# One maximum instead of a minimum and a maximum in GpSimd's 7168 hidden-layer instructions

## The chip, the cores and the metric

The kernel runs on one core of a Trainium2 chip. The metric is the device time of one execution in microseconds (us), smaller being better. The engines are called by the names that the profile uses: PE (matmul), PEld (the loading of PE's weights), DVE (VectorE), ACT (ScalarE), POOL (GpSimd), and SP (SyncE, which here only issues DMAs).

## The reference

Four graph layers run one after the other on 64 independent graphs of 128 nodes with 128 features each. Each layer ends in a residual addition and a layer norm. Nearly all the time goes to the fourth, which computes a small network for each of the 128 x 128 edges of every graph:

```python
hi = jnp.einsum('bsh,hk->bsk', x, W1[:H])
hj = jnp.einsum('bsh,hk->bsk', x, W1[H:])
h = jax.nn.relu(hi[:, :, None, :] + hj[:, None, :, :] + b1)   # one hidden vector per edge (i, j)
y = jnp.einsum('bijk,kl->bijl', h, W2) + b2
y = _layernorm(y, gamma, beta)
out = jnp.einsum('bij,bijh->bih', adj, y)
```

## The kernel before

The first three layers run in groups of four graphs as a software pipeline over all engines; they fill roughly the first 350 us. The rest is the **edge stage**, and the change lies in it alone.

In the edge stage the features `k` lie on the partitions. For a graph, `a = hi + b1` and `b = hj` are 128 x 128 tiles in `ab` (two buffers, loaded from DRAM by SP). For a target node `j` the hidden tile is `relu(a + b_j)` over all 128 source nodes, where `b_j` is one column, that is one number per partition. The kernel uses `relu(a + b_j) = max(a, -b_j) + b_j`. GpSimd makes only `max(a, -b_j)`, with `-b_j` as a pointer to a column of `ab`; what the missing `b_j` contributes after the second matmul is a bias row that was computed ahead (`c_kept`, loaded in pieces into `cb`) and is added by one wide matmul per bank (L552).

The target nodes of a graph are handled in 8 chunks of J = 16. Of each 16, GpSimd makes 14 hidden tiles (`hidden`, L840 to L848) and ScalarE the other 2 as a true relu (`relus`, L712). So GpSimd has 112 such instructions per graph and 7168 in all. They go out in pieces of 8 and 6; `hid` has room for HR = 4 pieces, and ahead of each piece GpSimd waits for the matmuls that read the piece four before it (`s_z`).

PE multiplies each hidden tile by the centred weights (L559, the bias first, L552) into PSUM, 4 target nodes to a bank, in a ring of two chunks (`edge_chunks`). It waits for the hidden piece (`s_hid`) and for DVE to have used up what the bank held (`s_acc`). ACT squares and sums each of the 16 results of a chunk (`squares`, L722, two instructions each), takes the root (`deviation`, L730), and makes two hidden tiles. DVE inverts (L1074), weighs by the adjacency (L1079) and adds the 16 results into an accumulator (L1102). Once per graph, after its seventh piece, GpSimd also scales and adds the residual for the graph before (`scale`, L853 and L855), and ACT takes one more root (L735).

Order is the order of the code on each engine, with semaphores between them; no scheduler takes part. All loops over graphs are hardware loops.

Of the kernel before, what the change touches and what calls it, by code (L numbers as in the profile page):

```python
# [24 lines left out]
ALU = mybir.AluOpType  # L25
# [7 lines left out]
def graph_layers_kernel(nc, x, adj, w0, b0, w1, a1, w2, b2, e_w1, e_b1, e_w2, e_b2, e_gamma, e_beta, out):  # L33
# [15 lines left out]
    HR = 4  # L49
# [3 lines left out]
    PJ = J - AJ  # L53
    AR = 4
    HALF = 4
    BIG = 3.0e38

    with ExitStack() as ctx:
        def sb(name, shape, dt=F32):
            return ctx.enter_context(nc.sbuf_tensor(name, shape, dt))  # L60
# [35 lines left out]
        hid = sb("hid", [P, HR, PIECE, P])  # L96
# [35 lines left out]
        ab = sb("ab", [P, 2, 2, P])  # L132
# [643 lines left out]
        def _(pool):  # L776
# [64 lines left out]
            def hidden(b, buf, h, first):  # L841
                if not (first and h < HR):
                    pool.wait_ge(s_z, (b * PIECES + h - HR + 1) * (PIECE // BANK))
                    pool.sem_inc(s_pturn)  # L844
                for m in range(PIECE if h % PER == 0 else PIECE - AJ):
                    j = h * PIECE + m
                    last = nc.gpsimd.tensor_scalar(hid[:, h % HR, m, :], ab[:, buf, 0, :], BIG, ab[:, buf, 1, j:j + 1],  # L847
                                                   ALU.min, ALU.max)  # L848
                last.then_inc(s_hid, 1)

            def scale(b):
# [9 lines left out]
            def edge_graph(b, half, buf):  # L861
                pool.wait_ge(s_ab2[buf], half * 32 + 32)
                pool.sem_inc(s_pturn)
                for h in range(PIECES):
                    hidden(b, buf, h, False)
                    if h == SCALE_AT:
                        scale(b - 1)
# [3 lines left out]
            for h in range(PER):  # L871
                hidden(0, 0, h, True)
# [3 lines left out]
            for h in range(PER, HR):  # L876
                hidden(0, 0, h, True)
# [272 lines left out]
```

## Time and profile before

| | |
|---|---|
| median of 3 runs | 2935.89 us (2927.40 to 2939.18) |
| the profiled execution, its own time | 2926.47 us |
| its span, first to last instruction | 2924.6 us |
| busy share of the span | ACT 95%, POOL 93%, PE 90%, DVE 90% |
| mean granted clock of PE | 0.99 of full speed |

Share of busy time is the time in which an instruction of an engine is in flight. Instructions on an engine can overlap, so the mean duration of one (366 ns for the hidden tile) is longer than the distance from one start to the next. Where four engines are busy nine tenths of the time, the share doesn't say which one sets the pace; what has to be found is who never waits.

### The profile page before, as it was taken

The page shows a single profiled execution, that of the slowest core. Times are in us where ns is not written, and L with a number is a line of the kernel's source. Part 1 is how long each engine was busy: PE and PEld are TensorE (multiplying, and loading weights), DVE is VectorE, ACT ScalarE, POOL GpSimd, SP SyncE. Part 2 cuts the span into 40 slices and gives each one's busy share as a digit, 9 for nine tenths or more (in the row PEclk, how much of TensorE's full clock was granted, in tenths as well). Part 3 has the DMA queues.
Part 4 walks back from the last instruction along what each step waited for, and adds up shares of the span by engine and source line. Part 5 has one row for each costly group of instructions (what it writes and reads, how often), then busy time and mean ns, then how long its engine had stood idle before and what let it go on. Part 6 is the DMA issues. An engine that isn't in the chain of part 4 may idle for free.

```text
span 2924.6 us, 101287 instructions
## 1 busy us (share of the span) xinstructions
PE 2636.2 (90%) x20130; PEld 2403.7 (82%) x20130; DVE 2644.2 (90%) x10517; ACT 2790.5 (95%) x18627; POOL 2716.0 (93%) x7515
## 2 busy tenths in 40 slices
PE   5888699999999999999999999999999999999997
PEld 4776488888888888888888888888888888888887
DVE  4878389999999999999999999999999999999998
ACT  3888599999999999999999999999999999999998
POOL 2556599999999999999999999999999999999998
PEclk9999899999999999999999999999999999999999
DMA  3343200000000000000000000000000000000000
GB/s 95 111 123 104 61 18 8 5 8 8 8 8 8 5 8 8 8 8 8 6 7 8 8 8 8 7 6 8 8 8 8 8 6 8 8 8 8 8 5 7
DMA packets 117243, 56.31 MB, mean 19 GB/s; under 512 B 32064, under 2 KB 115520, under 8 KB 117056
## 3 DMA queue, kind: packets, MB, share of 16 engines
q1 hardware_dynamic: 117056, 54.69, 6.9%
q14 instruction: 176, 1.44, 0.2%
q8 instruction: 11, 0.18, 0.0%
HBM read 35.78 MB, written 18.87 MB: 19 GB/s over the span
## 4 chain that ended last, share of the span: by engine, by line
POOL 74%; issue 12%; ACT 7%; PE 4%; DVE 1%; POOLq 1%; DMA 0%; SPq 0%; ACTq 0%; DVEq 0%
POOL hid L847 73%; ACT y L588 2%; ACT junk L722 1%; PE psum L400 1%; POOL fin L853 1%; ACT att L625 1%; PE psum L487 1%; DVE acc L1102 1%; POOLq L844 0%; PE psum L520 0%; PE psum L446 0%; ACT supp L655 0%; DMA rowB<-in_L_gnn_b_dram 0%; ACT crest L579 0%; ACT adjT L579 0%
## 5 line engine op out<-in xcount | busy, mean ns | idle before, releaser
L847 POOL TENSOR_SCALAR hid<-ab 128x128 f32<-128x128 f32 x7168 | 2481.5, 366 | 0.0
L1102 DVE SCALAR_TENSOR_TENSOR acc<-psum,wt,acc 128x128 f32<-128x128 f32 x8064 | 2154.3, 337 | 53.9
L722 ACT ACTIVATE junk<-psum 128x128 f32<-128x128 f32 x8192 | 2161.2, 384 | 7.9 <-PE psum L559 1.5
L722 ACT ACTIVATION_READ_ACCUMULATOR junk<-psum 128x1 f32 x8192 | 2042.5, 317 | 0.0
L559 PEld LDWEIGHTS psum<-w2c,hid 128*128 128x128 f32 x14336 | 1930.2, 192 | 70.6
L559 PE MATMUL psum<-w2c,hid 128*128 128x128 f32 x14336 | 1933.1, 275 | 0.0
L552 PE MATMUL psum<-cb,ones 128*128 128x512 bf16 x2048 | 782.1, 382 | 191.0 <-POOL hid L847 125.1
L712 ACT ACTIVATE hida<-ab 128x128 f32 (+1 forms) x1024 | 513.2, 514 | 0.0
L552 PEld LDWEIGHTS psum<-cb,ones 128*128 128x128 bf16 x2048 | 202.7, 99 | 297.6 <-DVE acc L1102 285.3
L559 PE MATMUL psum<-w2c,hida 128*128 128x128 f32 x2048 | 312.4, 275 | 0.0
L559 PEld LDWEIGHTS psum<-w2c,hida 128*128 128x128 f32 x2048 | 269.8, 192 | 0.1
L730 ACT ACTIVATE sd<-ss,eps_c 128x16 f32<-128x16 f32 x512 | 207.8, 406 | 0.1
L1074 DVE RECIPROCAL rs<-sd 128x16 f32<-128x16 f32 x512 | 127.6, 249 | 78.7 <-ACT sd L730 73.7
L1079 DVE TENSOR_TENSOR wt<-rs,adj_all 128x16 f32<-128x16 f32 x512 | 134.8, 263 | 0.2 <-issue 0.2
L788 POOL TENSOR_TENSOR lnrs<-lnve,half_c 128x4 f32<-128x4 f32 x48 | 48.7, 1015 | 70.4 <-DVE lnve L942 70.4
L588 ACT ACTIVATE y<-y,lnrs 128x128 f32<-128x128 f32 x192 | 79.2, 497 | 10.0 <-POOL lnrs L790 10.0
L1091 DVE TENSOR_SCALAR acc<-psum,wt 128x128 f32<-128x128 f32 x128 | 44.2, 346 | 18.3 <-DVE wt L1079 18.2
L795 POOL TENSOR_TENSOR dtmp<-dtmp,half_c 128x4 f32<-128x4 f32 x16 | 16.1, 1009 | 41.7 <-DVE dtmp L960 41.7
L400 PE MATMUL psum<-ident,y 128*128 128x128 f32 x192 | 31.5, 290 | 22.4 <-ACT y L588 22.4
L814 POOL CAST c<-crest 128x512 bf16<-128x512 f32 x16 | 10.0, 627 | 44.1 <-DMA c_kept<-c 24.3
L1011 DVE SCALAR_TENSOR_TENSOR y<-psum,y 128x512 f32<-128x512 f32 x16 | 11.1, 691 | 41.7 <-POOL y L800 41.7
L400 PEld LDWEIGHTS psum<-ident,y 128*128 128x128 f32 x192 | 22.0, 146 | 28.1 <-ACT y L588 28.1
(124 smaller groups left out, 1203.9 us busy)
## 6 DMA issues: line engine op xcount, KB each, us to landing
cb<-c_kept SPq DMA_DIRECT2D x512, 10.5 KB
c_kept<-c SPq DMA_DIRECT2D x48, 128.0 KB, 3.0
xq<-in_x_dram SPq DMA_DIRECT2D x16, 256.0 KB, 2.8
adjq<-in_adj_dram SPq DMA_DIRECT2D x16, 256.0 KB, 2.9
x_all<-in_x_dram SPq DMA_DIRECT2D x16, 256.0 KB, 3.4
adj_all<-in_adj_dram SPq DMA_DIRECT2D x16, 256.0 KB, 3.8
adjr<-in_adj_dram SPq DMA_DIRECT2D x16, 256.0 KB, 2.8
a_kept<-ats SPq DMA_DIRECT2D x16, 256.0 KB, 2.4
```

Source lines behind the costliest of these rows:

```text
L400: last = nc.tensor.transpose(bank[k][:, g * P:(g + 1) * P], source[:, g, :], ident[:, :])
L552: nc.tensor.matmul(z_of(c, k * BANK, BANK), ones16[:, :], cb[:, c % CR, k * BANK * P:(k + 1) * BANK * P], start=True, stop=False, skip_gro ...
L559: last = nc.tensor.matmul(z_of(c, m), made, w2c[:, :], start=False, stop=(m == (k + 1) * BANK - 1), skip_group_check=True)
L588: last = nc.scalar.activation(y[:, g, :], y[:, g, :], ACT.Identity, bias=lnrs[k][:, 1, g:g + 1], scale=lnrs[k][:, 0, g:g + 1])
L712: last = nc.scalar.activation(hida[:, i % AR, m, :], a_of[:, bass.ds(buf * (2 * P), P)], ACT.Relu, bias=a_of[:, bass.ds(at + (P + i * J + ...
L722: last = nc.scalar.activation(junk[:, slot * J + m, :], z_of(c, m), ACT.Square, accum_out=ss[:, slot, m:m + 1])
L730: nc.scalar.activation(sd[:, slot, :], ss[:, slot, :], ACT.Sqrt, bias=eps_c[:, 0:1], scale=1.0 / P)\
L788: nc.gpsimd.tensor_tensor(lnrs[k][:, 0, :], lnve[k][:, :], half_c[:, :], ALU.pow).then_inc(s_pw[k], 1)
L847: last = nc.gpsimd.tensor_scalar(hid[:, h % HR, m, :], ab[:, buf, 0, :], BIG, ab[:, buf, 1, j:j + 1], ALU.min, ALU.max)
L1074: nc.vector.reciprocal(rs[:, slot, :], sd[:, slot, :]).then_inc(s_inv, 1)
L1079: nc.vector.tensor_tensor(wt[:, slot, :], rs[:, slot, :], adj_all[:, bass.ds(b, 1), c * J:(c + 1) * J].rearrange("p g j -> p (g j)"), ALU. ...
L1102: nc.vector.scalar_tensor_tensor(out=a, in0=z_of(c, m), scalar=wt[:, slot, m:m + 1], in1=before, op0=ALU.mult, op1=ALU.add).then_inc(s_acc, 1)
```

## The change

The instruction `tensor_scalar` of GpSimd took the tile through two operations, `min` with the immediate 3.0e38 and then `max` with the pointer. Now it takes it through one, `max` with the pointer, and the second operation is left empty (`None`). No value here comes near the constant, so the same is computed. The number of instructions, their order on every engine, their tiles and their semaphores stay as they are; the constant is no longer defined.

```diff
     HALF = 4
-    BIG = 3.0e38
...
                 for m in range(PIECE if h % PER == 0 else PIECE - AJ):
                     j = h * PIECE + m
-                    last = nc.gpsimd.tensor_scalar(hid[:, h % HR, m, :], ab[:, buf, 0, :], BIG, ab[:, buf, 1, j:j + 1],
-                                                   ALU.min, ALU.max)
+                    last = nc.gpsimd.tensor_scalar(hid[:, h % HR, m, :], ab[:, buf, 0, :], ab[:, buf, 1, j:j + 1], None,
+                                                   ALU.max)
                 last.then_inc(s_hid, 1)
```

## Rows read from the trace of the kernel before

**Rows 1.** The page: busy time, and the chain of work that ended last, by engine and line

```profile
PE 2636.2 (90%) x20130; PEld 2403.7 (82%) x20130; DVE 2644.2 (90%) x10517; ACT 2790.5 (95%) x18627; POOL 2716.0 (93%) x7515
...
POOL 74%; issue 12%; ACT 7%; PE 4%; DVE 1%; POOLq 1%; DMA 0%; SPq 0%; ACTq 0%; DVEq 0%
```

**Rows 2.** Busy time by stretches (columns as in the first row)

```profile
core 0: us, PE busy (x) PEld busy (x) DVE busy (x) ACT busy (x) POOL busy (x), PEclk, DMA share, GB/s
...
1000.00:1500.00 500.00, 463.91 (x3616) 429.03 (x3614) 472.92 (x1873) 498.69 (x3532) 497.60 (x1432) 1.00 0.03 7
```

**Rows 3.** Who waited for whom, 500 to 2900 us (total us, times, longest)

```profile
PEld psum L552 <- DVE acc L1102: 273.7, 543, 0.9
PE psum L552 <- POOL hid L847: 112.3, 330, 0.8
...
DVE rs L1074 <- ACT sd L730: 57.5, 223, 0.8
...
POOL fin L855 <- POOL fin L853: 11.3, 61, 0.2
ACT junk L722 <- PE psum L559: 0.2, 1, 0.2
```

**Rows 4.** POOL in order of time, at two neighbouring graphs' `scale` (start, us, what)

```profile
1011.73 4.84 POOL L847 TENSOR_SCALAR hid<-ab 128x128 f32<-128x128 f32 x14
1016.53 0.46 POOL L853 TENSOR_TENSOR fin<-fin,gammaB 128x128 f32<-128x128 f32 x1
1017.17 0.46 POOL L855 TENSOR_TENSOR fin<-fin,x_all 128x128 f32<-128x128 f32 x1 [0.18 <-POOL fin L853]
1017.61 0.72 POOL L847 TENSOR_SCALAR hid<-ab 128x128 f32<-128x128 f32 x2
...
1056.37 0.46 POOL L853 TENSOR_TENSOR fin<-fin,gammaB 128x128 f32<-128x128 f32 x1
```

**Rows 5.** ACT in order of time: the seam of two chunks, one chunk later, then a stall

```profile
1013.61 0.52 ACT L712 ACTIVATE hida<-ab 128x128 f32 x1
1013.90 0.40 ACT L722 ACTIVATE junk<-psum 128x128 f32<-128x128 f32 x1
...
1018.80 0.40 ACT L722 ACTIVATE junk<-psum 128x128 f32<-128x128 f32 x1
...
1020.70 0.40 ACT L722 ACTIVATION_READ_ACCUMULATOR junk<-psum 128x1 f32 x1
1021.15 0.28 ACT L722 ACTIVATE junk<-psum 128x128 f32<-128x128 f32 x1
```

**Rows 6.** ACT in order of time: the seam with the extra root, once per graph

```profile
1003.46 0.53 ACT L712 ACTIVATE hida<-ab 128x128 f32 x1
1003.75 0.42 ACT L735 ACTIVATE fsd<-fmv,eps_c 128x1 f32<-128x1 f32 x1
1004.24 0.28 ACT L722 ACTIVATE junk<-psum 128x128 f32<-128x128 f32 x1
```

**Rows 7.** POOL's groups by shape (count, busy us, mean ns of one, idle before)

```profile
L847 POOL TENSOR_SCALAR hid<-ab 128x128 f32<-128x128 f32 x7168 | 2481.5, 366 | 0.0
L788 POOL TENSOR_TENSOR lnrs<-lnve,half_c 128x4 f32<-128x4 f32 x48 | 48.7, 1015 | 70.4 <-DVE lnve L942 70.4
L855 POOL TENSOR_TENSOR fin<-fin,x_all 128x128 f32<-128x128 f32 x64 | 29.2, 457 | 11.6 <-POOL fin L853 11.5
L853 POOL TENSOR_TENSOR fin<-fin,gammaB 128x128 f32<-128x128 f32 x64 | 29.0, 453 | 9.7 <-DVE fin L1053 9.7
...
L822 POOL CAST c<-crest 128x512 bf16<-128x512 f32 x16 | 10.2, 636 | 0.3 <-POOL crest L816 0.3
...
L790 POOL TENSOR_TENSOR lnrs<-lnrs,lnnm 128x4 f32<-128x4 f32 x48 | 9.6, 199 | 3.8
```

**Rows 8.** Line 847 by itself: durations of one, first and last start

```profile
L847 POOL TENSOR_SCALAR hid<-ab x7168: 357/364/478, 350.7 to 2910.2; 128x128 f32<-128x128 f32 x200
```

**Rows 9.** Busy time by stretches of 50 us (columns as in rows 2)

```profile
250.00:300.00 50.00, 41.67 (x281) 33.33 (x280) 39.64 (x157) 42.70 (x114) 31.41 (x39) 1.00 0.28 76
300.00:350.00 50.00, 30.60 (x142) 19.73 (x140) 17.84 (x78) 23.46 (x60) 18.62 (x23) 0.83 0.23 64
```

## The prediction, made before the changed kernel was run

> **What bounds the kernel now.** I read the page's busy shares first [rows 1], and they don't decide: four engines lie between 90% and 95%. The chain of work that ended last names POOL for 74% of the span, with most of the 12% "issue" between its instructions; the reader should take that as a candidate, since a chain follows one engine as long as that engine never waits. The stretches confirm it for the edge stage: in 500 us in its middle POOL is busy 497.6 and ACT 498.7, DVE 472.9 and PE 463.9 [rows 2]. So two engines compete for the part of the bound, and PE and DVE have slack. The waits say the same from the other side [rows 3]: over 2400 us POOL waits 11.3 us in all, each time for its own instruction before, and ACT 0.2; PE waits for POOL 330 times, 112.3 us in sum, and its weight load for DVE 543 times.
>
> Which of the two is it? POOL, by the order of time. From one graph's `scale` to the next are 1056.37 - 1016.53 = 39.84 us [rows 4]. Fourteen hidden tiles take 4.84 us, the last one of 0.364 in full [rows 8], so the distance from start to start is (4.84 - 0.36) / 13 = 0.344 us; 112 of them are 38.6 us, and with the two instructions of `scale` and the wait between them (1017.61 - 1016.53 = 1.08, and some 0.1 of wider spacing around) that is the whole period. POOL runs back to back.
>
> ACT only looks as full. A chunk of its own work, when nothing stalls it, is 1018.80 - 1013.90 = 4.90 us with the same duration of 0.40 at both ends, so its backlog has neither grown nor shrunk [rows 5]. Eight make 39.20. The extra root adds, between the end of the relu and the end of the first square, (4.52 - 3.99) - (14.30 - 14.13) = 0.53 - 0.17 = 0.36 us [rows 5, 6]. That is 39.56 us per graph against 39.84 used. The missing 0.28 us is where ACT catches up with PE: the square at 1021.15 starts only after the instruction before it has ended at 1021.10, and takes 0.28 instead of 0.40, so the backlog is gone there [rows 5]. **POOL sets the pace, and ACT is 0.7% behind it.**
>
> **The change, term by term.** Nothing is added, removed or moved: 7168 instructions of one kind change their form. They run from 350.7 to 2910.2 us [rows 8], after another on the engine that never waits, so whatever one of them gets dearer counts 7168 times. Whatever it gets cheaper counts only until ACT's 39.56 us: 0.28 us per graph, which 0.28 / 112 = 2.5 ns per instruction already reach. A gain is worth at most 0.28 x 63 = 18 us, and a loss has no cover at all. This lopsidedness matters more for the forecast than the guess of a price.
>
> The price itself isn't in the trace, because no instruction of the new form is. It has to be bounded by POOL's other rows [rows 7]. **From below:** a multiplication of two inputs takes 199 ns for 4 elements per partition and 453 to 457 for 128, so (455 - 199) / 124 = 2.06 ns per element above a fixed 191 ns. The cast, one input and no arithmetic, takes 636 ns for 512 elements, which above the same fixed part is 0.87 ns per element, or 191 + 111 = 302 ns for 128. The clamp now takes 366. If all of the 64 ns between were the second operation, the new form would save up to 64 ns, 459 us if nothing else stood behind; ACT lets 18 of them through. **From above:** the only instructions in the trace that do one arithmetic operation on a 128x128 float32 tile are the two of `scale`, at 453 and 457 ns, 89 ns more than the clamp with its two. And if the 64 ns are a fixed price of the pointer, and a routine for the one-operation form ran at the 2.06 ns per element of those rows, it would take 191 + 64 + 264 = 519 ns, 153 more than now.
>
> So the two-operation form is the cheapest arithmetic on a tile of this size that POOL shows, and the number of operations isn't what sets the price on this engine: `pow` on 4 elements takes 1015 ns where a multiplication on 4 takes 199, each of them one operation [rows 7]. It goes by the routine that serves an operation or a pair of them. The trace proves that the pair of a minimum and a maximum is served well; it doesn't show that any other form is. I take the row nearest in work, one operation on 128x128 float32: +89 ns. **Sum:** 7168 x 89 ns = 638 us on the path, 2926.5 + 638 = 3564 us. The profiled execution's own time, 2926.5, is 9 us below the median of the three runs shown and lies at their lower end, so I count from it.
>
> Against this value speaks that the rows of `scale` read two tiles, where the new form reads one. The Trainium skill holds exactly that: in "GPSIMD Engine Reference", section "Performance versus the Vector engine", two inputs share one read port and so cost about 2.5 cycles per element, while a body of up to two operations on one input is bound by the port at 1.03 cycles. The trace agrees with the difference between its two-input and one-input rows, 2.06 against 0.87 ns per element. If the same routine serves both forms, that rule makes the second operation free, and the sum is zero; that is the second case below.
>
> What waits behind a slower POOL: nothing new. PE, ACT and DVE wait for `hid`, and their waits absorb no part of the loss, for POOL has no idle time that it could give back. The one condition is PE's clock. At the forecast, PE is busy 37.1 us (463.9 / 500 x 40) of a period of 39.84 + 112 x 0.089 = 49.8 us, three quarters. A stretch in which it was busy 41.67 us of 50 kept the full clock of 2.4 GHz; one with 30.60 of 50 was granted 0.83, a mixture of the two levels [rows 9]. At 0.83 PE's work would be 45 us per graph, still below 49.8.
>
> **The rivals.**
>
> *The same (time 2926 us, 0.17).* The second operation rides along, and the 366 ns are port, fixed part and pointer. For it: one-input rows are the cheap ones, and in the clamp only (366 - 302) ns are left to explain. It also covers that the empty second slot is run through as a copy, so that the change does not do what it says, and a saving that ACT's own small stalls eat. Against it: it needs one routine for both forms.
>
> *Faster (2908 us, 0.15).* The second operation costs some of the 64 ns, POOL's period falls below ACT's, and ACT becomes the bound at 39.56: 2926.5 - 18 = 2908 us, whether 3 or 64 ns are saved. It decides from 2.5 ns per instruction. For it: the cast's slope. Against: only a saving that is nearly all of the 0.28 us clears half a per cent.
>
> *Slower, but by the higher bound (4023 us, 0.10 at or above it).* The pointer's price comes on top of a slow element loop: 7168 x 153 ns = 1097 us. The rows exclude nothing beyond it. Were PE held at the lower level of 1.2 GHz for good, it would need 74 us per graph and become the bound, 2926.5 + 63 x 34.4 = 5090 us; no stretch in rows 9 does that, so it has 0.02 of the 0.10.
>
> **How the numbers follow.** Slower by the single-operation row, anywhere from a few ns to 153 ns per instruction: 0.58; above that 0.10; same 0.17; faster 0.15. About half a per cent (15 us) is what a measurement of this kernel can tell from no change. The predicted time is that of the likeliest case, 3564 us; by itself that case runs from about 2960 us (+5 ns) to 4023. The range over all has to take in both other signs: from 2904, a little under ACT's bound, to 4025, which leaves about 1 in 10 out above. Faster 0.15, same 0.17, slower 0.68.
>
> **What would show it.** The group of the hidden tiles on POOL gives the price directly: 455 ns where it is 366 now. If slower, the distance between two `scale` instructions must be 39.84 us + 112 x the difference, ACT's squares must begin to wait for PE by about as much (0.2 us in all now), PE must wait for POOL at nearly every piece, and the weight load's 273.7 us behind DVE must shrink, since DVE then is early. If faster, POOL gets idle time before L847 for the first time, with PE as releaser, and ACT's stall of 0.28 us per graph goes. The forecast is wrong if the group's mean stays at 366 or falls; it is right in sign and wrong in size if the mean rises by something other than 89.

## The result, and the profile after

| | before | after |
|---|---|---|
| median | 2937.21 us (4 runs) | 4584.31 us (4 runs, 4581.65 to 4586.70) |
| ratio, 95% interval | | 1.562 (1.558 to 1.565) |
| profiled execution | 2926.47 us | 4581.65 us |
| mean granted clock of PE | 0.99 | 0.91 |

One of the two operations in 7168 instructions was taken away, and the kernel became 56% slower. The page of the changed kernel (line numbers are one lower than before, since one line is gone); the busy row, then the chain that ended last, then the costliest groups:

```profile
PE 3040.6 (66%) x20130; PEld 2709.2 (59%) x20130; DVE 2638.5 (58%) x10517; ACT 2965.8 (65%) x18627; POOL 4377.3 (96%) x7515
...
POOL 74%; issue 13%; ACT 5%; PE 5%; DVE 2%; POOLq 1%; DMA 0%; SPq 0%; ACTq 0%; DVEq 0%
...
L846 POOL TENSOR_SCALAR hid<-ab 128x128 f32<-128x128 f32 x7168 | 4143.1, 601 | 0.0
L721 ACT ACTIVATE junk<-psum 128x128 f32<-128x128 f32 x8192 | 2157.1, 278 | 1489.1 <-PE psum L558 1487.2
```

The crowd at 90% of [rows 1] is gone: POOL alone is full. One hidden tile takes 601 ns instead of 366 [rows 7], and POOL's busy time for them grew by 4143.1 - 2481.5 = 1661.6 us, against 1655.2 us that the whole execution grew by. The count is the same 7168. The order of time on POOL, from one `scale` to the next, answers to [rows 4]:

```profile
1042.38 0.46 POOL L852 TENSOR_TENSOR fin<-fin,gammaB 128x128 f32<-128x128 f32 x1
1043.02 0.46 POOL L854 TENSOR_TENSOR fin<-fin,x_all 128x128 f32<-128x128 f32 x1 [0.18 <-POOL fin L852]
1043.46 64.72 POOL L846 TENSOR_SCALAR hid<-ab 128x128 f32<-128x128 f32 x112
1108.14 0.46 POOL L852 TENSOR_TENSOR fin<-fin,gammaB 128x128 f32<-128x128 f32 x1
```

The distance from start to start is (64.72 - 0.60) / 111 = 0.578 us where it was 0.344, and 1108.14 - 1042.38 = 65.76 us are one graph where 39.84 were. The two instructions of `scale` cost what they did.

Who waited for whom, 500 to 4500 us, answers to [rows 3]:

```profile
DVE rs L1073 <- ACT sd L729: 1648.7, 486, 5.9
ACT junk L721 <- PE psum L558: 1416.8, 1101, 3.0
PEld psum L551 <- DVE acc L1101: 1170.4, 668, 2.5
PE psum L551 <- DVE acc L1101: 897.4, 501, 2.3
PE psum L551 <- POOL hid L846: 466.2, 332, 2.1
...
POOL fin L854 <- POOL fin L852: 11.3, 61, 0.2
```

POOL waits for nobody but its own instruction before, as in the kernel before, and PE, ACT and DVE now wait for long. Two rows here mislead, however: PE's waits seem to be mostly for DVE. A matmul of L551 needs both the hidden piece (`s_hid`) and the bank (`s_acc`), and the profile names the event that it takes for the last. Two rows in order of time decide it, the last instruction of a piece on POOL and the matmul on PE:

```profile
1021.00 0.64 POOL L846 TENSOR_SCALAR hid<-ab 128x128 f32<-128x128 f32 x1
...
1021.76 0.39 PE L551 MATMUL psum<-cb,ones 128*128 128x512 bf16 x1 [1.11 <-DVE acc L1101]
```

The tile is ready at 1021.64, and PE starts 0.12 us later. This repeats without exception: in 500 to 4500 us the trace has 810 matmuls of L551 that followed more than 0.5 us of idle PE, and each started 0.128 to 0.132 us after the end of a POOL piece, the 488 that are labelled DVE like the 322 that are labelled POOL. An event of DVE can't lie at so constant a distance. PE waited for POOL.

### The profile page after: what moved, and what is told of

Its sections match the earlier page's. It is cut to its first block, busy times and chain, and to the rows that moved or that the text cites. A ratio compares the mean times of both kernels' runs of the same rounds, so it can differ in the third digit from the quotient of the medians.

```text
span 4579.8 us, 101287 instructions
## 1 busy us (share of the span) xinstructions
PE 3040.6 (66%) x20130; PEld 2709.2 (59%) x20130; DVE 2638.5 (58%) x10517; ACT 2965.8 (65%) x18627; POOL 4377.3 (96%) x7515
## 4 chain that ended last, share of the span: by engine, by line
POOL 74%; issue 13%; ACT 5%; PE 5%; DVE 2%; POOLq 1%; DMA 0%; SPq 0%; ACTq 0%; DVEq 0%
POOL hid L846 73%; PE psum L558 2%; ACT junk L721 2%; DVE acc L1101 1%; ACT y L587 1%; PE psum L551 1%; PE psum L399 1%; ACT att L624 1%; POOL fin L852 1%; PE psum L486 0%; POOLq L843 0%; ACT sd L729 0%; PE psum L445 0%; PE psum L519 0%; ACT supp L654 0%
## 5 line engine op out<-in xcount | busy, mean ns | idle before, releaser
L846 POOL TENSOR_SCALAR hid<-ab 128x128 f32<-128x128 f32 x7168 | 4143.1, 601 | 0.0
L558 PEld LDWEIGHTS psum<-w2c,hid 128*128 128x128 f32 x14336 | 2229.9, 218 | 99.8
L558 PE MATMUL psum<-w2c,hid 128*128 128x128 f32 x14336 | 2222.2, 302 | 0.0
L551 PE MATMUL psum<-cb,ones 128*128 128x512 bf16 x2048 | 867.0, 423 | 1440.6 <-DVE acc L1101 922.4
L721 ACT ACTIVATION_READ_ACCUMULATOR junk<-psum 128x1 f32 x8192 | 1695.2, 207 | 0.0
L551 PEld LDWEIGHTS psum<-cb,ones 128*128 128x128 bf16 x2048 | 213.0, 104 | 1618.4 <-DVE acc L1101 1210.7
L711 ACT ACTIVATE hida<-ab 128x128 f32 (+1 forms) x1024 | 421.8, 412 | 0.0
L729 ACT ACTIVATE sd<-ss,eps_c 128x16 f32<-128x16 f32 x512 | 162.9, 318 | 0.1
L1078 DVE TENSOR_TENSOR wt<-rs,adj_all 128x16 f32<-128x16 f32 x512 | 112.9, 220 | 0.2
L933 DVE BATCH_NORM_STATS2 lnst<-y 128x6 f32<-128x128 f32 x192 | 41.9, 281 | 1.6
L854 POOL TENSOR_TENSOR fin<-fin,x_all 128x128 f32<-128x128 f32 x64 | 29.3, 458 | 11.6 <-POOL fin L852 11.5
```

The source lines that it names most:

```text
L551: nc.tensor.matmul(z_of(c, k * BANK, BANK), ones16[:, :], cb[:, c % CR, k * BANK * P:(k + 1) * BANK * P], start=True, stop=False, skip_gro ...
L558: last = nc.tensor.matmul(z_of(c, m), made, w2c[:, :], start=False, stop=(m == (k + 1) * BANK - 1), skip_group_check=True)
L711: last = nc.scalar.activation(hida[:, i % AR, m, :], a_of[:, bass.ds(buf * (2 * P), P)], ACT.Relu, bias=a_of[:, bass.ds(at + (P + i * J + ...
L721: last = nc.scalar.activation(junk[:, slot * J + m, :], z_of(c, m), ACT.Square, accum_out=ss[:, slot, m:m + 1])
L729: nc.scalar.activation(sd[:, slot, :], ss[:, slot, :], ACT.Sqrt, bias=eps_c[:, 0:1], scale=1.0 / P)\
L1078: nc.vector.tensor_tensor(wt[:, slot, :], rs[:, slot, :], adj_all[:, bass.ds(b, 1), c * J:(c + 1) * J].rearrange("p g j -> p (g j)"), ALU. ...
```

## The experiments

The theory was that GpSimd runs each form of `tensor_scalar` in a routine of its own, that the pair of a minimum and a maximum has a fast one, and that the lone maximum falls to a slow one whose price is per element (A). The rivals were the pointer in first position (B), traffic of the other engines (C), and the empty second slot (D). The kernels with the other pairs, the partial change, the lone maximum on half a tile and the lone maximum without the pointer were run once each; their effects are hundreds of microseconds.

### A list of prices, with GpSimd alone

A kernel of nothing but GpSimd instructions, eight of each form in a row, each form on a line of its own:

```diff
+            for r in range(REPS):  # clamp_128
+                last = nc.gpsimd.tensor_scalar(o[:, r, 0:128], src[:, 0:128], BIG, ptr, ALU.min, ALU.max)
+            for r in range(REPS):  # max_128
+                last = nc.gpsimd.tensor_scalar(o[:, r, 0:128], src[:, 0:128], ptr, None, ALU.max)
...
+            for r in range(REPS):  # swap
+                last = nc.gpsimd.tensor_scalar(o[:, r, 0:128], src[:, 0:128], ptr, BIG, ALU.max, ALU.min)
```

> A list of prices, GpSimd alone: eight instructions of each form in a row, nothing else running. The layers are left out, and the output is the input. In the changed kernel the one-maximum form took 601 ns on 128 elements, the clamp 366 before. Theory A (the pair of a minimum, then a maximum has a routine of its own, and every other form goes through a general one that is dearer per element): the clamp stays near 364 and the lone maximum near 598 in isolation too; the difference of 234 ns at 128 elements grows to about 930 at 512 and falls to under 20 at 4; the swapped pair, two maxima, two minima, relu and a lone addition are all at 590 or more. Theory B (the pointer as first scalar is dear): the lone maximum with an immediate, and the clamp with two pointers, tell: the first is near 364, the second near 598, and the swapped pair near 598, but two maxima with the pointer second near 364. Theory C (the lone form suffers from the other engines' traffic): in isolation both forms are near 364. Theory D (an empty second slot is dear): all two-operation forms are near 364, all lone ones near 598.

POOL's groups by shape (count, busy us, mean ns of one):

```profile
L64 POOL TENSOR_SCALAR o<-t 128x512 f32<-128x512 f32 x8 | 12.3, 1556 | 0.1
L74 POOL TENSOR_SCALAR o<-t 128x128 f32<-128x128 f32 x8 | 5.5, 709 | 0.1
...
L99 POOL TENSOR_SCALAR o<-t 128x128 f32<-128x128 f32 x8 | 5.5, 712 | 0.1
L69 POOL TENSOR_SCALAR o<-t 128x128 f32<-128x128 f32 x8 | 5.5, 708 | 0.1
L59 POOL TENSOR_SCALAR o<-t 128x512 f32<-128x512 f32 x8 | 5.3, 687 | 0.1
L104 POOL TENSOR_SCALAR o<-t 128x128 f32<-128x128 f32 x8 | 4.7, 602 | 0.1
...
L54 POOL TENSOR_SCALAR o<-t 128x128 f32<-128x128 f32 x8 | 4.6, 600 | 0.1
...
L84 POOL TENSOR_SCALAR o<-t 128x128 f32<-128x128 f32 x8 | 4.0, 524 | 0.1
L114 POOL TENSOR_SCALAR o<-t 128x128 f32<-128x128 f32 x8 | 3.4, 446 | 0.1
L94 POOL TENSOR_SCALAR o<-t 128x128 f32<-128x128 f32 x8 | 3.4, 443 | 0.1
...
L49 POOL TENSOR_SCALAR o<-t 128x128 f32<-128x128 f32 x8 | 2.8, 368 | 0.1
L44 POOL TENSOR_SCALAR o<-t 128x4 f32<-128x4 f32 x8 | 2.2, 293 | 0.1
L89 POOL TENSOR_SCALAR o<-t 128x128 f32<-128x128 f32 x8 | 2.1, 293 | 0.1
...
L39 POOL TENSOR_SCALAR o<-t 128x4 f32<-128x4 f32 x8 | 1.9, 264 | 17.6 <-DMA t<-in_x_dram 17.6
```

In words, with float32 throughout:

| form | line | ns |
|---|---|---|
| min constant, max pointer (before): 4, 128, 512 elements | 39, 49, 59 | 264, 368, 687 |
| max pointer alone (after): 4, 128, 512 elements | 44, 54, 64 | 293, 600, 1556 |
| max pointer, then min constant | 69 | 708 |
| max constant, then max pointer | 74 | 709 |
| add pointer, then max 0 | 99 | 712 |
| add pointer alone | 104 | 602 |
| max constant alone | 84 | 524 |
| min constant, max constant | 89 | 293 |
| min pointer, max pointer | 94 | 443 |
| mult pointer, add pointer | 114 | 446 |

In isolation the two forms cost what they cost in the kernels, so C falls. The clamp runs at (687 - 368) / 384 = 0.83 ns per element, the lone maximum at (1556 - 600) / 384 = 2.49, three times as much; at 4 elements they differ by only 29 ns. A pointer adds 75 ns to the duration of the clamp (293, 368, 443 for none, one, two) and 76 to that of the lone maximum (524, 600), in whichever place it stands, which leaves nothing to B. Two-operation forms lie at both 443 and 709 ns, so D falls too. Of the pairs tried, two are fast: minimum then maximum, and multiply then add. That those two have routines of their own is the reading that fits; the trace shows prices and not code.

Theory A missed in parts. It wanted under 20 ns of difference at 4 elements and about 930 at 512, and found 29 and 1556 - 687 = 869. It had one fast pair, and there are two. It put every other form at 590 ns or more, and the lone maximum of a constant takes 524.

### The other pairs in the kernel

```diff
-... ab[:, buf, 0, :], BIG, ab[:, buf, 1, j:j + 1], ALU.min, ALU.max)
+... ab[:, buf, 0, :], ab[:, buf, 1, j:j + 1], BIG, ALU.max, ALU.min)
```

> The kernel before with the two operations in the other order: maximum with the pointer first, then the minimum with the constant; the result is the same. Theory A (only minimum-then-maximum has a fast routine): dearer than the lone maximum, 601 ns or more, 4580 us or more, since the general routine then runs two operations. Theory B (pointer as first scalar): 601 ns, 4580 us. Theory D (empty second slot): 366 ns, 2927 us.

The second kernel of this kind replaces `BIG` and `ALU.min` by `-BIG` and `ALU.max`:

> The kernel before with a maximum with minus the constant in place of the minimum with the constant; two operations, pointer second, the result is the same. Theory A (only the pair minimum, maximum is served fast): 601 ns or more, 4580 us or more. Theory B (pointer first is dear) and theory D (empty second slot is dear): 366 ns and 2927 us.

They took 5360.28 us and 5382.35 us, one run each. POOL's group with the swapped pair, and with the two maxima:

```profile
L847 POOL TENSOR_SCALAR hid<-ab 128x128 f32<-128x128 f32 x7168 | 4919.6, 707 | 0.0
```

```profile
L847 POOL TENSOR_SCALAR hid<-ab 128x128 f32<-128x128 f32 x7168 | 4939.4, 707 | 0.0
```

Two spellings of one and the same clamp, with the operations swapped, differ by 707 - 366 = 341 ns each and by more than 80% of the kernel's time. This rules B and D out inside the kernel as well: the pointer in second place and a filled second slot are of no help when the pair is another.

### The change in part

```diff
+                    if h % PER == 0:
+                        ... ab[:, buf, 1, j:j + 1], None, ALU.max)
+                    else:
+                        ... BIG, ab[:, buf, 1, j:j + 1], ALU.min, ALU.max)
```

> The change in part: the pieces of eight tiles in the new form (64 of 112 instructions per graph, 4096 in all), the pieces of six in the old one. If each instruction costs its own price and GpSimd never waits: 2926.5 + 4096 x 0.2325 = 3879 us, groups at 601 and 366 ns. If instead there were a cost of switching between routines or the loss sat in a wait, the sum would miss: above 3900, or below 3850.

3877.24 us, 2 us from the sum. POOL's two groups of hidden tiles, the new form and the old:

```profile
L848 POOL TENSOR_SCALAR hid<-ab 128x128 f32<-128x128 f32 x4096 | 2365.2, 594 | 0.0
L851 POOL TENSOR_SCALAR hid<-ab 128x128 f32<-128x128 f32 x3072 | 1078.1, 365 | 0.0
```

The new form is 7 ns shorter than the 601 that were expected, but from start to start the two forms lie 575 and 345 ns apart, as in the kernels that have one form throughout (577 and 344). So the loss is proportional to the instructions in the new form, and no price for changing between the forms shows. That the sum is met to 2 us is partly luck: the kernel before, run once beside this one, took 2958 us, 32 more than the 2926.5 that the sum starts from.

### The price per element and that of the pointer, in the kernel

The lone maximum on half a tile:

```diff
-                    last = nc.gpsimd.tensor_scalar(hid[:, h % HR, m, :], ab[:, buf, 0, :], BIG, ab[:, buf, 1, j:j + 1],
-                                                   ALU.min, ALU.max)
+                    last = nc.gpsimd.tensor_scalar(hid[:, h % HR, m, 0:w], ab[:, buf, 0, 0:w],
+                                                   ab[:, buf, 1, j:j + 1], None, ALU.max)
...
-                    edge_graph(p * 2 + k, p, k)
+                    edge_graph(p * 2 + k, p, k, P // 2)
```

> The changed kernel's lone maximum, on 64 of 128 source nodes from the third graph on (the same part left out as in the run with the clamp). The price list gives 2.49 ns per element for the lone maximum: 159 ns less for each of 62 x 112 = 6944 instructions, duration 441 ns, and 4581.65 - 1104 = 3477 us. If the dear part of the lone form were a fixed one, as with two lone instructions of 4 and 128 elements it isn't in isolation, the time would stay near 4200 (0.83 ns per element less).

It took 3428.89 us, with 441 ns for one, as the list said. My sum was 48 us off because it subtracted durations, and what counts on a full engine is the distance between starts. The row of 112 of them in order of time gives (46.15 - 0.44) / 111 = 0.412 us:

```profile
1028.31 46.15 POOL L847 TENSOR_SCALAR hid<-ab 128x64 f32<-128x64 f32 x112
```

With 0.578 - 0.412 = 0.166 us saved instead of 0.159, 6944 instructions give 4581.65 - 1153 = 3429 us. And the lone maximum without the pointer (`0.0, None, ALU.max`):

> The lone maximum with the constant 0 in place of the pointer (the hidden tiles then lack the target node, so the output is wrong). The price list has 524 ns against 600, a pitch 85 ns shorter: 4581.65 - 7168 x 0.085 = 3972 us. If the pointer were the whole of what the change cost, 366 ns and 2927 us.

3960.80 us, 11 from the forecast, with 528 ns for one. So the pointer's price is real, but it is paid in both forms and is no part of the loss. On a full engine it is more than its 75 ns of duration: (4581.65 - 3960.80) / 7168 = 87 ns per instruction. The list of prices agrees, from start to start: 489 and 574 ns for the lone maximum without and with a pointer, 256, 344 and 423 for the clamp with none, one and two.

### How much could a cheaper form have given?

The prediction put a lid of 18 us on any gain. Two kernels test it, each with the clamp. The first makes it half as wide from the third graph on:

> How much a cheaper instruction could have given: the kernel before with its clamp, but from the third graph on GpSimd writes only the first 64 of the 128 source nodes of each hidden tile (the others keep what an earlier graph left; the output of those graphs is wrong in these rows). By the price list one costs about 0.83 x 64 = 53 ns less, 5.9 us per graph, 370 us over 62 graphs if GpSimd alone set the time. Theory of the bound (ScalarE stands 0.28 us per graph behind GpSimd, and nothing else is nearer): 2908 us, ratio 0.994, GpSimd's waits for PE appear for the first time, ScalarE's stalls go. If GpSimd alone set the pace: 2557 us. If another loop (PE, VectorE) is already at the bound: 2926, ratio 1.000.

The second replaces the pointer by a constant (`BIG, 0.0, ALU.min, ALU.max`):

> The clamp with two constants (minimum with the huge one, maximum with 0), so without the pointer; the hidden tiles lack the target node and the output is wrong. Its price in isolation is 293 ns against 367. GpSimd by itself would save 7168 x 0.088 = 630 us (pitch 256 against 344.5 ns) and give 2296 us. With ScalarE as the next bound it gives 2911 us, as with half tiles: ratio 0.992. A second, independent way to make GpSimd cheaper; if the half tiles' 2911 had come from something else that they change, this run would differ from them.

Half tiles: 2911.49 us, ratio 0.992 (0.991 to 0.994). No pointer: 2901.64 us beside 2922.37, ratio 0.993 (0.992 to 0.995). POOL's group with half tiles (500 to 2900 us), the same without the pointer (whole execution), and POOL's longest wait with half tiles (500 to 2900 us):

```profile
L847 POOL TENSOR_SCALAR hid<-ab 128x64 f32<-128x64 f32 x6750 | 1964.1, 315 | 355.7 <-PE psum L559 342.4
```

```profile
L847 POOL TENSOR_SCALAR hid<-ab 128x128 f32<-128x128 f32 x7168 | 1874.6, 293 | 567.7 <-PE psum L559 539.7
```

```profile
POOL hid L847 <- PE psum L559: 342.4, 440, 2.5
```

GpSimd became 366 - 315 = 51 and 366 - 293 = 73 ns cheaper per instruction in duration. From start to start, which is what counts, it is more: 344 - 285 = 59 and 344 - 256 = 88 ns, 410 us (6944 of them) and 631 us in sum. The kernel won 23 and 21 us, 0.7%, a little over the 18 of the lid. POOL now waits for PE's release of `hid`, which it never did before in this stretch, and ACT is busy 499.1 of 500 us (500 to 1000 us). The distance from one `scale` to the next with half tiles (POOL in order of time) gives the new period:

```profile
1002.51 0.45 POOL L853 TENSOR_TENSOR fin<-fin,gammaB 128x128 f32<-128x128 f32 x1
...
1042.04 0.45 POOL L853 TENSOR_TENSOR fin<-fin,gammaB 128x128 f32<-128x128 f32 x1
```

1042.04 - 1002.51 = 39.53 us, where the prediction had worked out 39.56 for ACT. ScalarE 0.28 us per graph behind GpSimd was the right reading.

### A try to beat both, and what it met

GpSimd needs 0.28 us per graph less for those 0.7%. `scale` holds a multiplication of 0.45 us, and DVE has slack:

```diff
-                pool.wait_ge(s_fin, 3 * b + 1)
-                nc.gpsimd.tensor_tensor(fin[:, 1, :], fin[:, 0, :], gammaB[:, :], ALU.mult).then_inc(s_gam, 1)
...
+                if k == 5:
+                    dve.wait_ge(s_fin, 3 * b + 1)
+                    nc.vector.tensor_tensor(fin[:, 1, :], fin[:, 0, :], gammaB[:, :], ALU.mult).then_inc(s_gam, 1)
...
-            FINISH = {(0, 0): 0, (3, 3): 1, (4, 3): 2, (7, 4): 3, (7, 8): 4}
+            FINISH = {(0, 0): 0, (1, 2): 5, (3, 3): 1, (4, 3): 2, (7, 4): 3, (7, 8): 4}
```

> A version that may beat both: the multiplication with gamma, once per graph, goes from GpSimd to VectorE, which has slack; the hidden tiles keep the clamp. GpSimd gets some 0.5 us per graph shorter, more than the 0.28 us that part it from ScalarE. Theory of the bound (ScalarE next): 2908 us, ratio 0.994. If VectorE's added 0.35 us per graph lies on the loop through ScalarE and PE: no gain, or up to 10 us slower.

It took 3203.32 us, ratio 1.091 (1.090 to 1.093), and POOL stood behind the moved multiplication 55 times, 284.0 us in sum (500 to 2900 us). I blamed the place and moved it:

> The version that moved one multiplication per graph to VectorE lost 9%, because GpSimd then stood 5.24 us per graph behind that multiplication, which came a chunk later than the sum it had waited for before. Here it stands right behind that sum (third result of the chunk, where VectorE waits for the sum anyhow), and GpSimd asks for it one piece later. If the loss was the place and nothing else: GpSimd waits no more, its period falls below ScalarE's, 2908 us, ratio 0.992 as in the run with half tiles. If VectorE's added work is what costs: 2926 us or more, with ScalarE waiting for PE.

3199.40 us, ratio 1.095 (1.094 to 1.097), the same. The place was not it. POOL's wait for DVE is nearly gone, and POOL loses its time elsewhere. What the two have in common is the second row here (waits of the second kernel, 500 to 2900 us; the first has 208.2 us there):

```profile
POOL hid L847 <- PE psum L559: 238.2, 55, 4.3
DVE acc L1092 <- issue: 206.4, 54, 4.1
...
POOL fin L853 <- DVE fin L1054: 44.4, 54, 1.1
```

Once per graph DVE stands 3.8 us before its first instruction and waits for nothing that the profile shows. In the trace that is its loop's branch: from the branch back to the next record of the sequencer 3.5 us go by, against 0.27 in the kernel before. The body of that loop had grown by two instructions: one pass, from branch to branch, has 292 records on VectorE in the kernel before and 294 here. (The expectations below say 284, 285 and 286 for what the trace records as 292, 293 and 294; the steps of one and two are the same.) Two more kernels tell length from work. The first adds a tiny copy and a wait to the kernel before and moves nothing:

```diff
                 if k == 1:
+                    dve.wait_ge(s_gam, 2 * b + 1)
+                    nc.vector.tensor_copy(carrier[:, 1:2], carrier[:, 0:1])
                     dve.wait_ge(s_gam, 2 * b + 2)
```

> A control for the two versions that moved a multiplication to VectorE. Both traces show VectorE's loop over the graphs standing 3.5 us at its branch back, once per graph, where the kernel before stands 0.27 us; the loop's body had grown from 284 to 286 instructions. Here nothing is moved: the kernel before gets one 128x1 copy and one wait that is long fulfilled in that loop, again 286. If the length of the loop's body is what costs: 3.2 us at each branch, about 3200 us, ratio 1.09. If the moved multiplication or its place was the cause: 2927 us, ratio 1.00.

The second saves one of the two waits of the moved multiplication, which leaves 293 records:

```diff
-                                dve.wait_ge(s_fin, 3 * b - 2)
+                                finish(b - 1, 5)
```

> The multiplication on VectorE once more, put where VectorE already waits for the sum, so that a wait is saved and the loop's body has 285 instructions. If 285 still fit without the stop at the branch: GpSimd's period falls below ScalarE's and the kernel beats both, 2908 us, ratio 0.993. If they don't: 3200 us, ratio 1.09, as with 286.

3202.23 us, ratio 1.095 (1.093 to 1.096), and 3202.08 us, ratio 1.095 (1.093 to 1.096). The first of them:

```profile
DVE acc L1093 <- issue: 212.7, 55, 4.1
```

A copy of one column and a wait that is long fulfilled cost 9% of the kernel: what counts is not the work but the loop's body, and between 292 and 293 records lies an edge. Whether it is the body's length or the place in the program where the body ends, these kernels don't tell, since VectorE's code ahead of the loop is the same in all of them. What the engine does in those 3.5 us no run shows either.

The loss is 3202 - 2924 = 278 us for the loop's 62 passes, 4.5 us each, of which the branch itself explains 3.2. For the other 1.3 PE's rows in order of time in the kernel with the copy give a reason:

```profile
1033.42 0.61 PE L552 MATMUL psum<-cb,ones 128*128 128x512 bf16 x1 [4.03 <-DVE acc L1104]
1033.82 1.91 PE L559 MATMUL psum<-w2c,hid 128*128 128x128 f32 x8
...
1039.25 0.38 PE L552 MATMUL psum<-cb,ones 128*128 128x512 bf16 x1
...
1040.58 1.05 PE L559 MATMUL psum<-w2c,hid 128*128 128x128 f32 x8
```

The stretch behind the pause (columns as in [rows 2]):

```profile
1033.50:1037.50 4.00, 4.00 (x18) 3.76 (x19) 3.88 (x17) 1.14 (x8) 2.33 (x7) 0.50 0.01 2
```

DVE's pause leaves PE idle for 4.03 us, and behind it PE is granted 0.50 of its clock, the lower level of 1.2 GHz: eight matmuls take 1.91 us where they take 1.05 a few microseconds later. Three banks take 1039.25 - 1033.42 = 5.83 us, where three take 3.3 a little later. Those 2.5 us cover the 1.3, but no run kept the clock up to show how much of the loss is the clock.

No version that beats the kernel before came out of this: it would have to move the multiplication without lengthening that loop, and that wasn't tried.

## Why the prediction was wrong

**The bound: right.** POOL sets the pace, each instruction's price counts 7168 times, and nothing hides it. The partial change shows the proportion, and the two kernels with a cheaper clamp show the lid on the other side at 0.7%, with the period of 39.53 us where 39.56 was forecast.

**The sign: right, and for the reason given,** that POOL prices a form or pair and not the number of operations. The two swapped spellings at 366 and 707 ns show it outright. That the lone maximum is one of the dear forms the rows could not say; the prediction left 0.32 for same and faster, and some luck is in the sign.

**The size: wrong, and this is the step that failed.** "I take the row nearest in work, one operation on 128x128 float32: +89 ns." It measured +235 ns in duration and +234 in distance between starts, 2.6 times as much. The instruction `tensor_tensor` is no stand-in for `tensor_scalar` with one operation: it reads more and costs less, 455 against 601 ns.

**The upper bound fell with it.** It was built as 191 + 64 + 264 = 519 ns, of which the element part, 2.06 ns, came from `tensor_tensor` too. Measured are 2.49 ns per element, 55 ns more over 128 elements, and a fixed part of 600 - 319 = 281 ns where I had 255, 26 ns more; that is the 81 ns missing to 600. The text said that the rows exclude nothing beyond this bound, and then left what lies above it 10% of the chance and ended the range there. Those two sentences don't go together: an end that rests on another instruction's slope is no end.

**The rule weighed against it did not hold for this form.** By the Trainium skill ("GPSIMD Engine Reference", section "Performance versus the Vector engine") a body of up to two operations on one input is bound by the port at 1.03 cycles per element; at the 1.2 GHz of that section this is an estimate of 0.86 ns. The clamp's 0.83 ns agree. The lone maximum, with fewer operations and the same input, has 2.49, and the measurement decides. Its place among the rivals, no change, got 0.17.

**PE's clock: no obstacle, as forecast.** PE was granted 0.91 in the mean with a busy share of 66%, and at 43.8 us of the 65.76 per graph it was never the bound. The busy shares that the prediction compared don't order the clocks, though: the lone maximum without the pointer had 68% and 0.99, the partial change 72% and 0.95. The kernels with the other pairs ran at a mean of 0.85 and still came out at the sum of GpSimd's prices: 2926.5 + 7168 x 0.341 = 5371 us, 11 us from each of 5360 and 5382.

**Two signs that were named and didn't come.** The weight load's wait behind DVE was to shrink, and PE was to wait for POOL at nearly every piece. By the profile's labels the first grew from 273.7 to 1170.4 us, over different stretches, and the second stands at 332 times. By the times PE did wait for POOL at nearly every piece: 837 of its waits before L551 end 0.128 to 0.132 us after a piece, of 974 pieces in that stretch. And the first sign rested on a label in [rows 3]. In the kernel before, too, all 543 waits of the weight load that are labelled DVE end 0.122 to 0.126 us after a POOL piece, and PE's own 543 at 0.129 to 0.133, the 213 labelled DVE among them. Those 273.7 us were never a wait for DVE that a slower POOL could shrink. I had not thought of how the profile labels a wait for two semaphores.

## What to carry to other kernels

On GpSimd, write a `tensor_scalar` step on float32 as minimum-then-maximum or multiply-then-add even where one operation would do, measure before simplifying, and count a pointer as 75 ns of duration, or 79 to 88 ns where the engine is full. Before an operation that the trace doesn't show goes into a hot loop on GpSimd, time it by itself: eight instructions of each form in a kernel of 120 us would have settled this. And before an instruction is added to a long hardware loop, compare the time at its branch back, since one instruction too many can cost more than the work it carries. Where an instruction waits for two engines, don't go by the name in the profile: compare when it started with when each of the two finished.

## What the hardware did that I had not expected

- `tensor_scalar` on GpSimd, one input, 128x128 float32: 368 ns for min-max, 446 for multiply-add with two pointers, 600 for a lone maximum, 602 for a lone addition, 708 to 712 for the other pairs tried.
- The order of the two operations of a clamp decides between 366 and 707 ns.
- VectorE's loop with 292 records per pass goes back in 0.27 us, with 293 or 294 in 3.5 us. All four kernels beyond the edge took 3199 to 3203 us, some 270 to 280 us more than before, whatever the instruction added.
- A pause of 4 us of PE is paid for twice: in the kernel with the copy it stood 4.03 us and was then granted 0.50 of its clock in 1033.5 to 1037.5 us.
- The name behind a wait for two semaphores can be wrong in most of the cases: a start of PE 0.128 to 0.132 us after the end of a POOL piece is POOL's signature, and 488 of the 810 long waits with it bear the label DVE.
